# A bank count for each piece of the attention maximum, and two more PSUM banks and another order for routing

## What was changed

Each of the two products of a maximum step signals by itself, and each bank is reduced by its own instruction; a product waits only for the reduce that last read its own bank. The routing products (`turned`, `score`, `pos`) of groups 2 and 3 leave `ps_t` for a ring of their own, made of `ps_st[:, 2]` and `ps_o`. The shared weights' split and the statistics of group 2 come earlier in the last two blocks, and the two output products of the last block but one stand together. The tail is mixed in another order: routing of groups 2 and 3 is spread over chunks 0 to 2 of the shared layer, and one of its subtractions moves from VectorE to GpSimd in chunk 0. The first expert's rows are loaded ahead of the last store of the shared layer's result, and become events (`feed`, `erow`) of the list.

```diff
-    put(30, 1, 7, "end", ("ws", 0))
-    c(31, ("wl", 0))
-    put(31, 0, 6, "end", ("wload", 1))
-    put(31, 1, 5, "end", ("ws", 1))
-    put(31, 1, 6, "end", ("wl", 1), ("wload", 2))
-    put(31, 1, 7, "end", ("stat_a", 2), ("stat_b", 2))
+    put(30, 1, 3, "end", ("ws", 0))
+    d(30, ("wl", 0))
+    put(31, 0, 0, "end", ("wload", 1))
+    put(31, 0, 5, "end", ("ws", 1))
+    put(31, 1, 1, "end", ("wl", 1))
+    put(31, 1, 5, "end", ("stat_a", 2))
+    put(31, 1, 6, "end", ("stat_b", 2), ("wload", 2))
     put(31, 1, 8, "end", ("root", 2))
...
+                late = (ev, T - back) == (("out", LAST_D - 1, 1), LAST_T)
+                if 0 <= T - back < TURNS and not late:
                     plan.append((ev, T - back))
+                    if (ev, T - back) == (("out", LAST_D - 1, 0), LAST_T):
+                        plan.append((("out", LAST_D - 1, 1), LAST_T))
...
-    tail = av + [("up", 0, 0), ("norm_a", 2), ("norm_b", 2), total, ("silu", 0, 0), ("up", 0, 1), ("turned", 2, 0),
-                 ("turned", 2, 1), ("hid", 0, 0), norm, ("silu", 0, 1), ("low", 2, 0), ("low", 2, 1), ("hid", 0, 1),
-                 ("ws", 2), ("wl", 2), ("norm_c", 2), ("up", 0, 2), ("score", 2), ("scored", 2)] + outs
+    tail = av + [("up", 0, 0), ("norm_a", 2), ("norm_b", 2), total, ("silu", 0, 0), ("hid", 0, 0), ("up", 0, 1),
+                 ("turned", 2, 0), ("turned", 2, 1), norm, ("silu", 0, 1), ("low", 2, 0), ("low", 2, 1), ("norm_c", 2),
+                 ("hid", 0, 1), ("up", 0, 2), ("score", 2)] + outs
...
-    tail += [("down", 0), ("accout", 0)] + hidden(1, 0) + [("top", 3), ("mask_a", 3), ("mask_b", 3)] + hidden(1, 1)
-    tail += [("best_a", 3), ("best_b", 3), ("gexp", 3), ("hot_a", 3)] + hidden(1, 2) + [("hot_b", 3), ("hot_c", 3)]
-    tail += hidden(1, 3) + [("pos", 3), ("gates", 3), ("places_a", 3), ("places_b", 3)] + scats[3] + last(1)
-    tail += hidden(2, 0) + hidden(2, 1) + hidden(2, 2) + hidden(2, 3) + last(2)
...
+             ("best_a", 3), ("best_b", 3)] + last(1) + [("hot_a", 3), ("hot_b", 3), ("hot_c", 3), ("gexp", 3)]
+    tail += hidden(2, 0) + hidden(2, 1) + [("pos", 3), ("gates", 3), ("places_a", 3), ("places_b", 3)] + scats[3]
+    tail += hidden(2, 2) + hidden(2, 3) + last(2)
...
-    tail += last(3)
+    tail += last(3)[:-1] + [("feed",), ("erow", 0), ("erow", 1)] + last(3)[-1:]
...
+        if ev[0] in ROUTE_KINDS and ev[1] >= GROUPS // 2:
+            JOB[ev, T] = ROUTE_RING + route_jobs
+            route_jobs += 1
...
+        route_bank = (ps_st[:, 2, :], ps_o[:, :])
...
+                if ev[0] == "feed":
+                    sp.wait_ge(xslots_out, 16 * NT * TOPK)
+                    rows_of(0, 0)
...
+                if kind == "lowh" and ev[1] == 0:
+                    ht = ev[2]
+                    pool.wait_ge(hid_hi_done, ht + 1)
+                    pool.tensor_tensor(hid_lo[:, ht, :], hid32[ht][:, :], hid_hi[:, ht, :].bitcast(F32), ALU.subtract)\
+                        .then_inc(hid_done, 1)
...
-                    pe.wait_ge(max_done, T * MAX_T + (d * 2 + h) * MAX_STEPS + i + 1)
                     for bank_m, piece in enumerate((2 * i, 2 * i + 1)):
+                        pe.wait_ge(max_done, T * MAX_T + (d * 2 + h) * MAX_H + piece + 1)
                         c = d % 2 * 512 + piece // KEY_PIECES * P
                         lo = piece % KEY_PIECES * PIECE
-                        mm = pe.matmul(ps_m[:, bank_m, 0:PIECE_W + 1], q1[h][:, c:c + P], k1[pp][h][:, lo:lo + PIECE_W + 1],
-                                       start=True, stop=True)
-                    mm.then_inc(max_ready, 1)
+                        pe.matmul(ps_m[:, bank_m, 0:PIECE_W + 1], q1[h][:, c:c + P], k1[pp][h][:, lo:lo + PIECE_W + 1],
+                                  start=True, stop=True).then_inc(max_ready, 1)
...
-                    dve.wait_ge(max_ready, T * MAX_T + (d * 2 + h) * MAX_STEPS + i + 1)
-                    dve.tensor_reduce(piece_max[:, :, :].rearrange("p a k -> p (a k)")[:, 2 * i:2 * i + 2],
-                                      ps_m[:, :, 0:PIECE_W], AX.X, ALU.max).then_inc(max_done, 1)
+                    for bank_m, piece in enumerate((2 * i, 2 * i + 1)):
+                        dve.wait_ge(max_ready, T * MAX_T + (d * 2 + h) * MAX_H + piece + 1)
+                        dve.tensor_reduce(piece_max[:, piece // KEY_PIECES, piece % KEY_PIECES:piece % KEY_PIECES + 1],
+                                          ps_m[:, bank_m, 0:PIECE_W], AX.X, ALU.max).then_inc(max_done, 1)
```

More of the change, by code:

```diff
@@ new lines, in whole_plan @@
+    tail += [("silu", 0, 2), ("high", 0, 0), ("lowh", 0, 0), ("scored", 2), ("hid", 0, 2), ("ws", 2), ("wl", 2),
+             ("stat_a", 3), ("stat_b", 3), ("up", 0, 3), ("root", 3), ("high", 0, 1), ("lowh", 0, 1), ("top", 2),
+             ("silu", 0, 3), ("high", 0, 2), ("lowh", 0, 2), ("hid", 0, 3), ("mask_a", 2), ("mask_b", 2),
+             ("high", 0, 3), ("lowh", 0, 3), ("best_a", 2), ("best_b", 2), ("down", 0), ("accout", 0), ("up", 1, 0),
+             ("norm_a", 3), ("norm_b", 3), ("silu", 1, 0), ("hid", 1, 0), ("turned", 3, 0), ("turned", 3, 1),
+             ("hot_a", 2), ("up", 1, 1), ("hot_b", 2), ("hot_c", 2), ("low", 3, 0), ("low", 3, 1), ("gexp", 2),
+             ("norm_c", 3), ("silu", 1, 1), ("high", 1, 0), ("hid", 1, 1), ("lowh", 1, 0), ("score", 3), ("pos", 2),
+             ("up", 1, 2), ("gates", 2), ("places_a", 2), ("places_b", 2)] + scats[2]
@@ new lines, in whole_plan @@
+    tail += [("silu", 1, 2), ("high", 1, 1), ("hid", 1, 2), ("lowh", 1, 1), ("up", 1, 3), ("scored", 3), ("top", 3),
+             ("silu", 1, 3), ("high", 1, 2), ("hid", 1, 3), ("lowh", 1, 2), ("mask_a", 3), ("mask_b", 3),
+             ("best_a", 3), ("best_b", 3)] + last(1) + [("hot_a", 3), ("hot_b", 3), ("hot_c", 3), ("gexp", 3)]
+    tail += hidden(2, 0) + hidden(2, 1) + [("pos", 3), ("gates", 3), ("places_a", 3), ("places_b", 3)] + scats[3]
+    tail += hidden(2, 2) + hidden(2, 3) + last(2)
@@ L264, in whole_plan @@
     for ht in range(HIDS):
         tail += hidden(3, ht) + ([("ws1", ht)] if ht < WPIECES else [])
-    tail += last(3)
+    tail += last(3)[:-1] + [("feed",), ("erow", 0), ("erow", 1)] + last(3)[-1:]
     return plan + [(ev, LAST_T) for ev in tail]
-JOB_KINDS = ("k", "q", "v", "row", "sum", "out", "cen", "zt", "turned", "score", "pos")
+ROUTE_KINDS = ("turned", "score", "pos")
+JOB_KINDS = ("k", "q", "v", "row", "sum", "out", "cen", "zt", "erow") + ROUTE_KINDS
 def xattn_moe(nc, x, ctx_in, ln_m_g, ln_m_b, ln_l_g, ln_l_b, Wq, Wkv, Wout, group_c, expert_c, e_bias,
@@ L306, in xattn_moe @@
     JOB, HI_N = {}, {}
-    jobs = 0
+    ROUTE_RING = 1 << 20
+    jobs, route_jobs = 0, 0
     for ev, T in PLAN:
-        if ev[0] in JOB_KINDS:
+        if ev[0] in ROUTE_KINDS and ev[1] >= GROUPS // 2:
+            JOB[ev, T] = ROUTE_RING + route_jobs
+            route_jobs += 1
+        elif ev[0] in JOB_KINDS:
             JOB[ev, T] = jobs
@@ L317, in xattn_moe @@
             HI_N[ev[1:4], T] = len(HI_N) + 1
-    PADS = jobs % 2
     TURNED_IN = [T for ev, T in PLAN if ev[0] == "turned" and ev[2] == DT - 1]
-    J_EXPERT = jobs + PADS
+    J_EXPERT = JOB[("erow", 0), LAST_T]
+    assert J_EXPERT % 2 == 0 and jobs == J_EXPERT + DT
     assert DT == 2 and KT_N == KEY_TILES and TOPG == TOPK and B == 2 and TURNS == HP and HT == HIDS
@@ L325, in xattn_moe @@
     O_T = QUADS
-    MAX_T = O_T * 2 * MAX_STEPS
+    MAX_H = 2 * MAX_STEPS
+    MAX_T = O_T * 2 * MAX_H
     NEG_T = O_T * 2
@@ L508, in xattn_moe @@
         job_free = [sem(f"job_free{i}") for i in range(2)]
+        route_ready = [sem(f"route_ready{i}") for i in range(2)]
+        route_free = [sem(f"route_free{i}") for i in range(2)]
         var_ready, std_ready, z_ready, zt_ready = (sem(n) for n in ("var_ready", "std_ready", "z_ready", "zt_ready"))
@@ L538, in add_of, with bank_of, free_of, ready_of @@
             return T * ADD_T + (d * 2 + h) * (KT_N - 1) + kt
+        def bank_of(j):
+            return route_bank[j % 2] if j >= ROUTE_RING else ps_t[j % 2][:, :]
+        def free_of(j):
+            return (route_free if j >= ROUTE_RING else job_free)[j % 2]
+        def ready_of(j):
+            return (route_ready if j >= ROUTE_RING else job_ready)[j % 2]
         def bank_free(eng, j, more=0):
-            eng.wait_ge(job_free[j % 2], j // 2 + 1 + more)
+            eng.wait_ge(free_of(j), j % ROUTE_RING // 2 + 1 + more)
         def job_done(eng, j, more=0):
-            eng.wait_ge(job_free[j % 2], j // 2 + 2 + more)
+            eng.wait_ge(free_of(j), j % ROUTE_RING // 2 + 2 + more)
         def job_filled(eng, j, more=0):
-            eng.wait_ge(job_ready[j % 2], j // 2 + 1 + more)
+            eng.wait_ge(ready_of(j), j % ROUTE_RING // 2 + 1 + more)
         def pair_of(T, pp):
@@ L590, in of_expert, with rows_of @@
                 return w[bass.ds(e, 1)].rearrange("o (k p) n -> p (o k) n", p=P)
+            def rows_of(par, e):
+                sp.dma_start(xg[par][:, 0:CTL - 1, :],
```

(69 more changed lines are left out.)

19 lines of the change are left out of this document (3 added, 16 removed).

## What the kernel has to compute

```python
x = x + xattn(ctx, layernorm(x), ...)   # q from x, keys and values from [layernorm(ctx); lat]
def xattn(...):
    dots = einsum('bhid,bhjd->bhij', q, k) * 64 ** -0.5
    attn = softmax(dots, axis=-1)                       # needs each query's maximum over 1101 keys
    return einsum('bhij,bhjd->bhid', attn, v) @ Wout
xf = layernorm(x).reshape(-1, 256)                      # 2048 tokens
shared = silu(xf @ sg) * (xf @ su) @ sd
group_scores = l2norm(xf) @ l2norm(group_centroids).T   # best 4 of 8 groups
expert_scores = l2norm(xf) @ l2norm(expert_centroids).T + bias
top_scores, top_idx = top_k(where(group chosen, expert_scores, -1e9), 4)
gates = softmax(top_scores)
pos = running count of each expert's tokens; kept where pos < 320
out_e = silu(rows_e @ wg[e]) * (rows_e @ wu[e]) @ wd[e]      # 32 experts, 320 rows each
return x + shared + (sum over a token's experts of gate * out_e)
```

## The kernel as it stood

| what | before |
|---|---|
| time, median of 3 runs (lowest to highest) | 1708.82 us (1708.56 to 1709.96) |
| profiled execution: own time / span | 1708.1 us / 1706.4 us |
| TensorE matmul busy | 1520.7 us (89%) |
| VectorE busy | 1053.5 us (62%) |
| ScalarE busy | 797.0 us (47%) |
| GpSimd busy | 936.3 us (55%) |
| chain that ended last, by engine | PE 67%, DVE 17%, POOL 6%, ACT 6% |
| the maximum's reduce in that chain | 9% |

### Profiler output for the unedited kernel

One profiled execution on the slowest core, in us unless ns is written; L12 is line 12 of the kernel. 1 busy time (PEld: TensorE's weight loads), 2 busy tenths in 40 slices (PEclk: granted clock), 3 DMA queues, 4 the chain that ended last, 5 costly groups with the idle time before them and its releaser, 6 DMA issues.

```text
span 1706.4 us, 24003 instructions
## 1 busy us (share of the span) xinstructions
PE 1520.7 (89%) x8086; PEld 1070.6 (63%) x8086; DVE 1053.5 (62%) x1770; ACT 797.0 (47%) x1501; POOL 936.3 (55%) x747
## 2 busy tenths in 40 slices
PE   3798999998989989899899998987789999999995
PEld 3465555555555556555565555544678999999995
DVE  6556666576565656667666676565645666666662
ACT  3344444444444435544354443444225566666663
POOL 4456666666565665666557677784432343333433
PEclk8899999999999999999999999998798999999998
DMA  3032440000000000000001010111225676666664
GB/s 99 12 77 68 89 97 10 23 14 10 14 10 23 14 10 23 14 10 14 10 23 30 26 31 23 30 45 56 72 92 176 171 196 166 184 181 167 192 170 93
DMA packets 99283, 117.94 MB, mean 69 GB/s; under 512 B 10595, under 2 KB 78181, under 8 KB 99173
## 3 DMA queue, kind: packets, MB, share of 16 engines
q1 hardware_dynamic: 82149, 96.97, 19.4%
q0 software_dynamic: 17056, 19.97, 6.0%
HBM read 74.93 MB, written 35.06 MB: 64 GB/s over the span
## 4 chain that ended last, share of the span: by engine, by line
PE 67%; DVE 17%; POOL 6%; ACT 6%; issue 2%; DMA 0%; SPq 0%; POOLq 0%; DVEq 0%; ACTq 0%
PE ps_o L921 10%; DVE piece_max L1279 9%; PE ps_t L780 9%; PE ps_m L780 8%; PE ps_m L883 8%; PE ps_st L780 8%; POOL arena L725 5%; PE ps_st L906 4%; PE ps_t L941 4%; PE ps_st L910 3%; PE ps_st L817 2%; PE ps_o L817 2%; ACT arena_r L1546 2%; PE ps_t L986 2%; PE ps_t L889 2%
## 5 line engine op out<-in xcount | busy, mean ns | idle before, releaser
L725 POOL TENSOR_TENSOR arena<-arena 128x512 f32<-128x512 f32 (+1 forms) x512 | 662.0, 1294 | 388.9 <-ACT arena L1569 350.7
L1569 ACT ACTIVATE arena<-ps_st 128x512 f32<-128x512 f32 (+1 forms) x576 | 328.0, 597 | 492.3 <-PE ps_st L910 473.2
L1279 DVE TENSOR_REDUCE piece_max<-ps_m 128x2 f32<-128x738 f32 x384 | 353.2, 920 | 223.9 <-PE ps_m L883 221.3
L755 POOL DMA_INDIRECT acc_rows<-arena,ids x96 | 150.7, 1570 | 291.2 <-ACT arena L1629 263.5
L883 PE MATMUL ps_m<-arena_r 128*128 128x370 f32 x768 | 220.4, 368 | 76.5 <-DVE piece_max L1279 69.9
L921 PE MATMUL ps_o<-arena 128*64 128x512 f32 (+1 forms) x1152 | 272.3, 608 | 0.0
L906 PE MATMUL ps_st<-arena_r 128*128 128x512 f32 (+1 forms) x576 | 242.1, 420 | 0.7 <-ACT arena L1569 0.7
L883 PEld LDWEIGHTS ps_m<-arena_r 128*128 128x128 f32 x768 | 130.2, 191 | 175.2 <-DVE piece_max L1279 148.6
L910 PE MATMUL ps_st<-arena_r 68*128 68x512 f32 (+2 forms) x576 | 229.7, 399 | 0.4 <-DVE arena_r L1292 0.4
L921 PEld LDWEIGHTS ps_o<-arena 128*64 128x64 f32 (+1 forms) x1152 | 75.1, 138 | 145.1 <-issue 138.1
L780 PE MATMUL ps_m<-arena_r 128*128 128x320 f32 (+1 forms) x864 | 163.9, 325 | 1.2 <-DVE arena_r L1431 1.2
(11 more groups left out here) (183 smaller groups left out, 1859.3 us busy)
## 6 DMA issues: line engine op xcount, KB each, us to landing
arena<-in_L_ffn_wg_dram SPq DMA_DIRECT2D x32, 512.0 KB, 4.5
arena<-in_L_ffn_wu_dram SPq DMA_DIRECT2D x32, 512.0 KB, 6.2
arena<-in_L_ffn_wd_dram SPq DMA_DIRECT2D x32, 512.0 KB, 4.0
x_slots<-route SPq DMA_DIRECT2D x5, 2176.0 KB, 12.9
arena<-x_slots SPq DMA_DIRECT2D x32, 272.0 KB, 2.7
arena_r<-arena_r SPq DMA_DIRECT2D x30, 275.2 KB, 4.0
arena<-in_L_xattn_Wkv_dram SPq DMA_DIRECT2D x32, 128.0 KB, 2.4
arena<-x_slots SPq DMA_DIRECT2D x32, 68.0 KB, 2.4
```

Of the source, the lines that this page charges most:

```text
L725: pool.tensor_tensor(total, probsT[0:rows, h, 0, :] if kt == 1 else total, probsT[0:rows, h, kt, :], ALU.add).then_inc(added, 1)
L755: pool.indirect_dma_start(out=dst[:, :], in_=y_sb[par][:, c, 0:w], in_offset=None, compute_op=ALU.add, out_offset=bass.IndirectOffsetOnAxi ...
L1279: dve.tensor_reduce(piece_max[:, :, :].rearrange("p a k -> p (a k)")[:, 2 * i:2 * i + 2], ps_m[:, :, 0:PIECE_W], AX.X, ALU.max).then_inc(m ...
L1569: act.activation(probsT[0:rows, h, kt, :], ps_st[0:rows, n % 3, :], ACT.Exp).then_inc(exp_done, 1)
```

## A guess before measuring

The prediction took attention's runs of maximum steps to be bound by the loop of TensorE writing two banks and VectorE reading both, with no engine full. It summed 1708.8 - 38 (attention) - 15 (behind it) = 1656 us, range 1625 to 1690.

## Timing with the edit

The edit saved 3.5% of the run time.

| what | before | after |
|---|---|---|
| time, median (lowest to highest) | 1708.69 us (1705.45 to 1709.96) | 1648.63 us (1646.75 to 1649.27) |
| ratio, 95% interval | | 0.9649 (0.9633 to 0.9666) |
| profiled execution: own time / span | 1708.1 / 1706.4 us | 1648.19 / 1646.4 us |
| attention, to the start of the first shared product | 1164.7 us | 1120.5 us |
| tail, from there to the first expert's first product | 119.7 us | 103.5 us |

Of the 60 us of the two profiles, 44.2 lie in attention, 16.2 in the tail and none in the experts. The three stages are cut at the starts of the first `128x512` product into `ps_m` and of the first `128x320` product.

A forecast was written before the change was run, and what follows sets the result against it.

The forecast's parts named there:

- 38 us in attention: Attention: the gain expected from writing one bank while the other is read, 60 per cent of 63 us.
- 15 us behind it: Between 1180 and 1300 us: gain from two extra banks, earlier statistics and earlier row load, with some clock won back.
- 0.54 us for a reduce of 369 values: VectorE in attention: estimated time of one reduce, from 166 ns for 12 values and 920 ns for 738.
- 1.1 us for a step: Maximum steps in attention: the step falls from 1.62 to about 1.1 us, with two reduces at 1.08 us.
- 125 waits: Attention: TensorE's waits for the reduce in all 384 steps, from about 94 in 291 steps.
- 63 us: Attention: the full saving, 0.5 us in each of 125 waits, before any loss to new waits.
- 60 per cent: Attention: the share of 63 us taken to arrive, 38 us, since some of the gain turns into new waits.
- VectorE's reciprocal: Attention: a 3.3 us operation still in the same queue as the reduces, given as a reason for lost gain.
- the adds on GpSimd: Attention: 1.29 us each, they hold the normalisation that the output product needs; given as a reason for lost gain.
- VectorE's price: Attention: VectorE pays 0.16 us for every step, 60 us in all, mostly where it has idle time.
- the prediction's way to a slower result: VectorE paces attention, half its added 60 us lands on the path, the tail keeps its gaps: near 1735 us; slower 0.06.
- a third to a half of 30 us of idle time: Between 1180 and 1300 us: the part of TensorE's idle time to be won, with some clock, 15 us.

## Review

### Why the prediction came out right

The prediction was 1656 us in a range of 1625 to 1690, from 38 us in attention and 15 us behind it. Measured were 1648.6 us, with 44 and 16 us in the profiles.

**The cause of the gain.** Where several steps of a maximum followed each other, TensorE wrote two banks and VectorE read both, in turns, so a step took the sum of both: 1.62 us. With a count for each bank one is written while the other is read, and a step takes two reduces end to end, 1.07 us. With this part alone the kernel took 1663.5 us, 45.4 less than before. With the separate reduces and signals kept but the writing barred until both banks are read, it took 1684.8 us, 36.1 more than the whole change, and a step 1.52 us. The overlap therefore is most of the gain in attention. The finer signals alone are the smaller part: that same kernel took 13.5 us less than the one with the old maximum and everything else changed (1698.2 us). The Trainium skill, "PSUM — Partial Sum Buffer", section "Summary: rules for kernel authors", says for reading PSUM while matmuls run to take a different bank and to guard by bank with semaphores; what that is worth here is the 36.1 us.

**The size of a step.** The prediction took 0.54 us for a reduce of 369 values and 1.1 us for a step; the rows show 0.533 and 1.07 us. It took 125 waits in the kernel before; the trace has 128, of which 19 are left. The spacings from step to step that ended in one of the 128 waits became 60.6 us shorter in all (215.1 to 154.6 us), where 63 us were forecast.

**The share that arrives.** The prediction let 60 per cent of its 63 us arrive, and 44 of the 60.6 us did, 73 per cent, with up to about 3 of the 44 us within the scatter of the clock. The reasons that it gave for the loss were VectorE's reciprocal, which stands in one queue with the reduces, and the adds on GpSimd. They account for less than a third of it: the row product's wait for VectorE rose from 18.1 to 20.1 us, the output products' wait for GpSimd from 8.5 to 11.5 us. The wait of later projections for VectorE, from 5.2 to 7.3 us, makes 7.1 us of other waits in all. About as much is a term that the prediction did not have. The second product of a step now waits for its own bank, inside the busy time: from the start of a step's first product to that of its second lie 91.4 us over all 384 steps before and 106.7 us after, and 91.4 us again where the writing was barred until both banks are read. Of these 15.3 us, 7.6 fall in the last steps of the runs, where they lengthen the way to what comes next; the rest lies within the runs and is part of the 1.07 us. So the share was a guess that came out right to 6 us by luck, with half of the loss in a place that it did not name.

**VectorE's price.** The prediction gave 0.16 us for each step and 60 us in all. The busy time of the reduces rose from 353.2 to 378.0 us, so 25 us: two reduces back to back take 0.99 us, not twice 0.54. This term stood outside the sum, and its miss cost nothing, but it fed the prediction's way to a slower result, which put half of 60 us on the path. (Half of 60 us on 1708.8 us would make 1739 us, not the 1735 that it gave.) The Trainium skill, "VectorE: DVE Perf Modes", section "The TRN2 errata — SBUF-src ops pay a fixed extra latency per instruction", gives 120 cycles plus one per value for an operation that reads PSUM, at 0.96 GHz; that makes 509 ns for 369 values, an estimate by that page, where the trace has 533. The same section advises tiles of 512 elements or more, so that the latency of SBUF between instructions is paid less often. The reduces here read PSUM; going from 738 values to 369 cost 25 us of VectorE's time, and the part of the change that did it still gained 45 us.

**The tail.** 15 us were forecast from a third to a half of 30 us of idle time, and some clock. TensorE's waits there fell from 29.9 to 15.2 us, by half, and its busy time by 1.5 us, with a granted clock of 0.84 before and 0.91 after; the tail is 16.2 us shorter. Which part does what had been lumped together. In the profiles the tail took 119.7 us before and 120.4 us with the maximum's part alone. With the two banks added it took 118.8 us, and the waits for VectorE's normalisation (9.3 us), for its subtraction that empties a bank (6.1 us) and for its counts (4.6 us) stayed. With all of the change but the earlier load of the first expert's rows it took 111.5 us, 2.0 of them at a lower clock, and with all of it 103.5 us. So the earlier load is 6.0 us by the timelines, and 8.4 us by the times of the kernel without it, whose tail had a lower clock; the two banks in the old order gave about 2 us at most in the tail. The rest, 7 to 9 us, came with the new order, the earlier statistics and the subtraction moved to GpSimd; which of them brings it, and whether it needs the banks, stays open. The tail's parts alone, with the maximum as before, took 10.7 us off the time and not 16: their tail was nearly as short, 104.9 us, but the end of attention ahead of it, from the last row product on, got longer by 2.2 us, of which 1.7 are TensorE's busy time at a granted clock of 0.92 in place of 1.00.

**What limits now.** With each reduce cut to 184 columns, the kernel took 1606.1 us, 42.5 less than the whole change. VectorE's reduces still hold attention: inside the steps, where the time between the starts of the two products falls from 106.7 to 83.6 us, and ahead of the row product at the end of each maximum, where the wait falls from 20.1 to 8.0 us.

### What to carry to other kernels

When two engines hand a pair of banks back and forth as one unit, add up the loop in the timeline: if the period is the sum of both engines' work, a count for each bank can bring it down to the larger of the two, and it can pay even when the splitting makes the reader slower. Multiply the saving by the number of waits, not of steps, and do not count on all of it: here a quarter came back, half of that as a wait inside the last step of each run, where the idle time does not show it, and half as waits for other work. Before giving a wait more banks, look at what released it: where the releaser computes the data or stands behind other work in its own queue, as here in the tail, two more banks alone brought about 2 us and left the waits as they were.

### What the runs showed of the hardware

A reduce on VectorE takes 166 ns for 12 values from SBUF, and from PSUM 341 ns for 184 and 533 ns for 369, so 1.0 ns for each value more; two of 369 that follow each other take 0.99 us together and eight take 4.21 us, less than the single durations add up to. A wait of TensorE that falls inside a group of products does not show as idle time: the mean of the maximum's products rose from 366 to 377 ns, and the group of two from 0.61 to 0.77 us, with the work unchanged.
